# Order of the four tanh calls of a recurrent step: the high ones of both halves first, then the kept ones

### Which function is being tuned?

```python
xw = jnp.einsum('ntd,dh->nth', x, Wx) + b
def step(prev_h, xw_t):
    next_h = jnp.tanh(xw_t + prev_h @ Wh)
    return (next_h, next_h)
...
shared = jax.nn.silu(xf @ w1) * (xf @ w3) @ w2
...   # 8 experts, 2 for each token, sigmoid scores, gates normalised
h = jax.nn.gelu(jnp.einsum('nc,ech->enh', xf, W1e), approximate=False)
y = jnp.einsum('enh,ehc->enc', h, W2e)
routed = jnp.einsum('ne,enc->nc', combine, y)
return ((shared + routed) / 3).reshape(Bb, Tt, C)
```

### What does the change do?

In a step ScalarE had done, for the first half, the high tanh and the kept tanh, and then both for the second half. Now it does the high tanh of the first half, that of the second, the kept tanh of the first and that of the second. The operations, their shapes and the semaphores stay; no other engine's program changes.

```diff
@@ act_step @@
             for half in range(2):
                 k = slice(H * half, H * half + H)
                 act.wait_ge(pre_ready[half], (no + 1).v())
                 nc.scalar.activation(hp[:, s % 2, k, 0, :, :], pre[:, k, :, :], ACT.Tanh, scale=1.0 / WS)\
                   .then_inc(h_hi[half], 1)
+            for half in range(2):
+                k = slice(H * half, H * half + H)
                 nc.scalar.activation(hist[:, n.mod(2), k, :, s:s + 1], pre[:, k, :, :], ACT.Tanh, scale=1.0 / WS)\
                   .then_inc(h_kept[half], 1)
             if s < U - 2:
```

### What does the profiler show before the change?

How to read it: one execution, slowest core, us unless ns; L and a number is a source line. 1 busy time by engine, 2 the same in 40 slices (tenths; PEclk the granted TensorE clock), 3 DMA queues, 4 the chain that set the end, 5 groups by cost and what they waited for, 6 DMA issues and landing times.

```text
span 3181.4 us, 197028 instructions
## 1 busy us (share of the span) xinstructions
PE 2975.2 (94%) x81456; PEld 2806.0 (88%) x81456; DVE 2002.6 (63%) x11277; ACT 1547.6 (49%) x11117; POOL 438.9 (14%) x443
## 2 busy tenths in 40 slices
PE   7788999999999999999999999999999999999876
PEld 6787889999999999999999999999999999999754
DVE  6666676666666666666666666666666666666442
ACT  5555555455554554555555545555544444544211
POOL 0000001011111111111111110111111111111332
PEclk6688999999999999999999999999999999999988
DMA  3566533333333333333333323333333333332400
GB/s 113 198 195 185 174 117 106 97 100 100 97 102 102 99 104 96 97 107 103 97 97 102 105 89 104 101 104 97 103 103 101 96 103 102 104 99 86 123 18 1
DMA packets 138580, 336.11 MB, mean 106 GB/s; under 512 B 25949, under 2 KB 25949, under 8 KB 137696
## 3 DMA queue, kind: packets, MB, share of 16 engines
q1 hardware_dynamic: 114432, 272.99, 28.4%
q0 software_dynamic: 23264, 50.52, 5.2%
HBM read 275.90 MB, written 58.53 MB: 105 GB/s over the span
## 4 chain that ended last, share of the span: by engine, by line
PE 85%; DVE 6%; issue 4%; ACT 3%; DMA 1%; POOL 0%; DVEq 0%; SPq 0%; POOLq 0%; ACTq 0%
PE zb L850 25%; PE zb L858 24%; PE shared_up L956 11%; PE tile_up_and_down L1005 7%; PE tile_up_and_down L1019 5%; PE shared_down L969 5%; PE inputs_and_routes L914 3%; ACT hp L1120 2%; DVE pre L1286 2%; DVE hp L1293 1%; PE inputs_and_routes L992 1%; PE inputs_and_routes L1005 1%; DVE tile_room L1432 1%; DVE acc L1415 1%; PE shared_up L1019 1%
## 5 line engine op out<-in xcount | busy, mean ns | idle before, releaser
L1120 ACT ACTIVATE hp<-pre 128x4 f16<-128x4 f32 x4096 | 825.4, 202 | 1433.5 <-DVE pre L1286 1431.4
L850 PE MATMUL zb<-hp,wh 128*128 128x32 f16 x32768 | 1154.4, 177 | 96.7 <-ACT hp L1120 70.8
L850 PEld LDWEIGHTS zb<-hp,wh 128*128 128x128 f16 x32768 | 1040.7, 96 | 185.2 <-ACT hp L1120 129.4
L858 PE MATMUL zb<-hp,wh 128*128 128x32 f16 x32768 | 1182.0, 177 | 20.9 <-issue 14.2
L858 PEld LDWEIGHTS zb<-hp,wh 128*128 128x128 f16 x32768 | 1010.3, 96 | 28.1 <-issue 17.0
L1293 DVE TENSOR_TENSOR hp<-hist,hp 128x4 f16<-128x4 f32 x4096 | 666.5, 163 | 534.1 <-ACT hist L1122 456.0
L1286 DVE TENSOR_REDUCE pre<-zb 128x4 f32<-128x12 f32 x4096 | 682.0, 170 | 480.2 <-PE zb L858 378.8
L1122 ACT ACTIVATE hist<-pre 128x4 f32<-128x4 f32 x4096 | 788.3, 193 | 0.0
L956 PE MATMUL shared_up<-x1p,stream 128*128 128x128 f16 x6144 | 478.2, 221 | 10.0 <-issue 9.2
L956 PEld LDWEIGHTS shared_up<-x1p,stream 128*128 128x128 f16 x6144 | 366.5, 98 | 11.7 <-issue 8.7
L1132 ACT ACTIVATE zb<-xw 128x8 f32<-128x8 f32 x2048 | 342.1, 167 | 0.0
(11 more groups left out here) (132 smaller groups left out, 1902.9 us busy)
## 6 DMA issues: line engine op xcount, KB each, us to landing
stream<-shared_up_parts SPq DMA_DIRECT2D x256, 512.0 KB
stream<-shared_down_parts SPq DMA_DIRECT2D x256, 256.0 KB, 2.8
xn<-in_x SPq DMA_DIRECT2D x64, 128.0 KB
tile_room<-in_L_cond_W1e SPq DMA_DIRECT2D x16, 512.0 KB, 4.0
tile_room<-in_L_cond_W2e SPq DMA_DIRECT2D x16, 512.0 KB, 4.0
x_rows_all<-acc SPq DMA_DIRECT2D x64, 128.0 KB, 2.8
out<-acc SPq DMA_DIRECT2D x64, 128.0 KB
x_rows_all<-tile_room SPq DMA_DIRECT2D x4, 1792.0 KB, 9.2
```

What stands on the lines that cost most here:

```text
L850: nc.tensor.matmul(zs[:, to, j, 0:REP * B], wpart(wh, 1, k, (H * to + j) * P, P), h[:, k:k + 1, 0, :, 0].to_broadcast([P, REP, B]), start= ...
L858: mm = nc.tensor.matmul(zs[:, to, j, B:B + REP * B], wpart(wh, 0, k, (H * to + j) * P, P), h[:, k:k + 1, :, :, 0].to_broadcast([P, REP // ...
L1120: nc.scalar.activation(hp[:, s % 2, k, 0, :, :], pre[:, k, :, :], ACT.Tanh, scale=1.0 / WS)\
```

### What were the times without the change?

| what | value |
|---|---|
| time, median of three (lowest, highest) | 3202.02 us (3194.79, 3205.5) |
| profiled execution: time, span | 3183.12 us, 3181.4 us |
| TensorE busy, weight loads | 94%, 88% |
| VectorE, ScalarE, GpSimd busy | 63%, 49%, 14% |
| chain that ended last | PE 85%, DVE 6%, issue 4%, ACT 3% |
| granted TensorE clock, mean | 0.957 |

### Did it help?

The kernel now needs 3.8% more time.

| | median us | runs | ratio to before, 95% interval |
|---|---|---|---|
| before | 3202.85 | 4 | |
| after | 3325.73 | 4 | 1.0385 (1.0367 to 1.0402) |

The change costs 122.9 us, 0.060 us for each of the 2048 steps. The profiled execution of after took 3330.01 us; that of before, at 3183.12 us, was about 20 us under its own timed median, so the two traces lie 147 us apart and not 123.

A forecast was written before the change was run, and what follows sets the result against it. The prediction took TensorE, working right at the heels of the recurrence, as the busy engine. Losses of 0.115 us a step times 2048 gave 236 us, cut to 218 for slack: likeliest 3420 us, range 3335 to 3480.

The forecast's parts named there:

- The direction: Whole kernel: slower, with chance 0.92; faster 0.04, within 0.3% 0.04.
- the path: First kept tanh about 0.15 us later, VectorE's two subtractions with it, then TensorE's `high`, the sums and the next tanh.
- nothing is gained from the high tanhs: Second high tanh starts 0.17 instead of 0.21 us after the first; TensorE needs it only at about 0.2 us.
- what a tight step loses isn't given back: Pieces between the steps begin behind `high`, so they can't absorb the 0.15 us.
- the loss of a tight step: Both subtractions move by about 0.15 us; with no slack in `high`, a tight step loses the full 0.15 us.
- The shares: Of 20 timeline steps, 13 lose 0.15 us, 3 about 0.12 and 4 nothing: 0.115 us a step.

### Why was the prediction too high?

**The main cause.** In a step TensorE does 16 weight loads and matmuls with the low weights (`low`), then 16 with the high weights (`high`), whose first load needs the first half's low part of h and whose fifth needs the second half's. The low parts are VectorE's two subtractions, and each of these needs a kept tanh. Where TensorE starts `low` right behind the first high tanh (less than 0.075 us after its end; a tight step), that chain has no slack. Under the new order ScalarE stands idle until the second sum is there, a gap that the first kept tanh had filled almost for nothing. So in a tight step (medians) the first kept tanh starts 0.200 us later and the last one 0.095 us later. The second low part of h comes 0.107 us later, and TensorE's last weight load of the step 0.105 us later. The change measured 3325.73 us against 3202.85.

Four other kernels ran beside the kernel before, which took 3198.87 us there. The new order kept, but with the second high tanh freed from the second sum, so that the gap is gone, took 3209.3 us: the wait makes nearly all of the cost, the order by itself about 10 us. The old order with the second kept tanh alone made late (by 0.105 us, another operation being moved ahead of it) took 3319.1 us. With the new order and the first subtraction freed from its kept tanh the kernel took 3292.1 us, with the second one freed 3326.0 us. Thus the late second kept tanh alone carries 93 us of the loss. The late first one is enough for all of it, since VectorE does the second subtraction behind the first; how much of that is the first low part itself isn't shown.

TensorE's granted clock was 0.957 in the trace of before and 0.949 in that of after. That isn't the cause: in 1791 of the 2047 steps TensorE had its full clock throughout in both traces, and these got 0.069 us longer in the mean, against 0.072 us over all steps. The other 256, with a stretch at the lower clock in at least one trace, got 0.097 us longer, which adds about 7 us to the loss of 147 us that these two traces show.

**The direction was right, and most of the path.** The prediction had the kernel slower, because the kept tanh of the first half moves behind the second high tanh, VectorE's subtractions wait for it, and TensorE was already waiting for the second of them. It said too that nothing is gained from the high tanhs: the second one starts 0.200 us after the first now, 0.207 before, and TensorE's last load of `low` starts 0.650 us after it in both. And what a tight step loses isn't given back: from the eighth load of `high` to the next high tanh pass 0.441 us (median) in both kernels.

**The step that failed: the loss of a tight step, taken as 0.15 us.** It measured 0.097 us (median length of a tight step 1.345 us before, 1.442 after). The prediction let the two subtractions "run one behind the other in 0.36 us" and moved both by the delay of the first kept tanh. The delay of that tanh was in fact larger than forecast, 0.20 us: the second high tanh starts not at 0.17 us, when its sum ends, but about 33 ns behind that end, at 0.200 us, and the kept tanh 0.112 us behind it. But the second subtraction doesn't inherit this delay, as before the change it did not wait for the first kept tanh. Before, it started 0.200 us behind the first, not because the first (0.163 us long) was in its way but because its own operand, the second kept tanh, ended only 0.101 us ahead of it. With both operands there it starts 0.106 us behind the first. It therefore moved by 0.107 us, about what its own kept tanh moved. With the first subtraction freed from its kept tanh the second started 0.102 us behind the end of its own, and the kernel still took 3292.1 us.

The Trainium skill, in "Perfetto Trace Analysis", section DVE / Act Engine Instruction (TENSOR_ADD, Activation, etc), says that the recorded time of such an instruction runs until its write is acknowledged, while the next one may begin its reads once the first has finished executing. The trace agrees: after the change subtractions of 164 ns start 106 ns apart.

**The shares were a little off as well.** From 20 steps the prediction took 65% of them as losing the full amount, 15% about 0.12 and 20% nothing. Sorted by the gap ahead of `low` in the trace of before, 1043 of its 2047 steps (51%) are tight and got 0.099 us longer in the mean; 457 (22%), where `low` began 0.075 to 0.125 us behind the high tanh, got 0.091 longer; the other 547 (27%) got 0.005 longer. 0.51 × 0.099 + 0.22 × 0.091 + 0.27 × 0.005 is 0.072 us a step, 147 us in these two traces. The prediction's sum was 0.115 us, or 236 us, which it cut to 218 us for more slack elsewhere. With the measured losses its own shares give 0.65 × 0.099 + 0.15 × 0.091 = 0.078 us, about 160 us. So the size of the loss makes most of the miss, and the shares little of it. Against the 122.9 us of the timed runs the forecast of 218 was 1.8 times too large, and 3325.73 us lies below its range.

### What carries over to other kernels?

Before two independent results are grouped on an engine, look at when their inputs come. An operation between them that seems to delay the second may be standing in a gap in which the engine has nothing to do, and then it is almost free; moved, it pushes what stands behind it by a whole slot, here 0.10 us in a tight step, and there are 2048 steps in a row. To move a delay along a chain, ask for each instruction which of its waits ended last: an instruction takes over only what passes the slack of its own last input, and a pair drawn together in a timeline can hide a gap. A share of tight steps read from 20 steps is too thin a base for a sum over 2048.

### What did the hardware show?

- Small instructions overlap in the records of these traces. Tanhs of 192 to 205 ns start 95 to 112 ns apart, subtractions of 164 ns as little as 106 ns apart; the length of a group divided by its count is then not the length of one.
- Hand-overs in a tight step: 102 ns from the end of a kept tanh to the start of the subtraction that waits for it, 53 to 55 ns from the end of a subtraction to the weight load that it releases, 52 ns from the end of the first high tanh to the first load of `low`.
- A weight load that waits shows up little in busy shares: TensorE is 94% busy before and after, although the last load comes 0.105 us later in a tight step of 1.4 us. The Trainium skill says in "Perfetto Trace Analysis", section Tensor Engine Instruction (MATMUL, LD_WEIGHTS), that matmul ends are an estimate and not observed; the recorded matmuls of the steps here last 177 or 178 ns each in the mean though their loads follow about every 25 ns, which fits. The length of a run of 16 loads (0.47 us free, 0.60 with a stop in the middle) shows the wait.
